# A four-layer graph network on 8 cores: two stack transfers of the first head issued ahead of the wait for the keys' low part

## The chip, the cores and the metric
The kernel runs on the 8 cores of one Trainium2 chip. Each core works on two of the 16 graphs and holds all the weights; nothing is exchanged between cores. The metric is the device time in microseconds of the slowest core.

## What is computed
`x` is 16 graphs of 512 nodes with 256 features, `adj` the 16 adjacency matrices of 512 by 512. Four layers follow each other, each with a layer norm and a relu ahead of it and a residual sum behind it. Layers 0 and 2 are attention by sums (a score is a leaky relu of s_i + s_j), layers 1 and 3 are attention by dot products with 8 heads of 32 features. The change touches only these two. Cut to what matters:

```python
q = heads(x @ Wq); k = heads(x @ Wk); v = heads(x @ Wv)
scores = jnp.einsum('bhnd,bhmd->bhnm', q, k) / sqrt_dk
scores = jnp.where(mask, scores, -jnp.inf)
attn = jax.nn.softmax(scores, axis=-1)
out = jnp.einsum('bhnm,bhmd->bhnd', attn, v)
# layer 1: x = x + relu(out) @ Wo
# layer 3: x = x + gate * h + (1 - gate) * out, gate = sigmoid([out, h] @ Wg.T + bg), h = relu(layernorm(x))
```

## The kernel before
A step is a tuple of a kind, a number v and further numbers. v runs from 0 to 7: v // 2 is the layer, v % 2 the graph. A table written by hand (`TABLE`) puts all steps in one order; each engine walks its own copy of it, in which kinds are moved later or earlier by a few places (`DELAY`). Each engine does its steps strictly in that order, and waits on semaphores for what a step needs. `done(event, step)` is the count at which an event of a step has come.

In layers 1 and 3 (v = 2, 3, 6, 7) scores are made from operands of reduced precision, so queries and keys are cut into a high and a low part. Per v and per half b of the heads (four heads each) this goes so:

- `qk v b 0` (queries) and `qk v b 1` (keys): PE makes 128 x 512 numbers in a bank of `pmisc` (L1048). ScalarE copies them, rounded, into `split` (L624, event `hi_ready`). VectorE writes the remainder beside them (L787, event `lo_ready`). `split` has four slots: 0 high queries, 1 low queries, 2 high keys, 3 low keys.
- SP carries `split` into `stack[b]` (L478 to L490). For each of 4 heads it issues three transfers of 32 partitions x 2 slots x 512 numbers, 128 KB each. They fill rows 0 to 31 with slots 0 and 2 (high, high), rows 32 to 63 with slots 0 and 3 (high queries, low keys), and rows 64 to 95 with slots 1 and 2 (low queries, high keys). A matmul over these 96 rows gives the three products in one go. All twelve transfers of a (v, b) are issued back to back on SP's queue.
- `sc v n`: PE's matmul L1078 makes one score tile of 128 x 512. The first tile of a head waits until the three transfers of that head have landed (`stacked[b][head]` at the value of `stacks(v, b)`). Tiles come in the order head 0, 0, 1, 1, 2, 2, 3, 3, and again for the other half of the rows.
- VectorE adds the mask and takes the row's minimum (L832), ScalarE exponentiates (L696), PE transposes (`tr`, L1085), ScalarE or VectorE moves the transposed tile out (L705, L426), PE multiplies by the values (`pv`, L1112).

The next `qk` steps may overwrite `split` only when all transfers that read it have landed (`split_free`). SP waits on `scores_made` (L485) before it overwrites `stack[b]`, until the last score step that read the old contents is made.

Around the first score of v = 6, PE's order is: `qk 6 0 0`, `qk 6 0 1`, `rb 3 1` (L1119), `pv 3 3` (L1112), `y 3 0` (L1126), `sc 6 0`, `sc 6 1`, `y 3 1` (L1126).

Of the kernel before, what the change touches and what calls it, by code (L numbers as in the profile page):

```python
# [45 lines left out]
def graph(v):  # L46
    return v % 2
# [171 lines left out]
def users(*kinds):  # L219
    return [s for s in ORDER if s[0] in kinds]  # L220
# [45 lines left out]
def unpack(n):  # L266

    return n // 16, 2 * ((n // 8) % 2) + n % 2, (n % 8) // 2
# [7 lines left out]
def build(nc, x_in, adj_in, w0, w0t, a12_in, wq1, wk1, wv1, wo1, w2, w2t, a_cols_in, wq3, wk3, wv3, wg3, bg, out):  # L276
    with ExitStack() as ctx:
# [6 lines left out]
        def sem(name):  # L284
            return ctx.enter_context(nc.semaphore(name))
# [67 lines left out]
        S = {e: sem("s_" + e) for e in sorted(TOTAL)}  # L353
# [26 lines left out]
        def done(event, step):  # L380

            return COUNT[event, step]
# [56 lines left out]
        @block.sync  # L439
        def _(sp):  # L440
            def load_x(g):
                for j in range(2):
                    half = x_in[g, 2 * P * j:2 * P * (j + 1), :].rearrange("(t p) d -> p t d", p=P)
                    sp.dma_start(x[g][:, 2 * j:2 * j + 2, :], half).then_inc(x_loaded[g][j], 16)

            def load_w(dst, src, loaded):
                sp.dma_start(dst, src.rearrange("(c p) n -> p c n", p=P)).then_inc(loaded, 16)

            def load_adj(g):
                sp.dma_start(adj[g].rearrange("p (t n) -> p t n", t=NT),  # L450
                             adj_in[g, :, :].rearrange("(t p) n -> p t n", p=P)).then_inc(adj_loaded[g], 16)

            load_x(0)
            load_w(w0t_s, w0t, w0t_loaded)
            load_w(a12[:, :, :], a12_in, w0t_loaded)
            load_w(w0_s[:, :, 0:D], w0, w0_loaded)
            load_x(1)
            load_adj(0)
            load_adj(1)
            for name, src in (("q1", wq1), ("k1", wk1), ("v1", wv1)):  # L460
                load_w(w_s[name][:, :, :], src, w_loaded[1])
            load_w(w_s["o1"][:, :, :], wo1, w_loaded[1])
            load_w(w2t_s, w2t, w_loaded[2])
            load_w(w_s["2"][:, :, :], w2, w_loaded[2])
            sp.dma_start(a_cols[:, :, :], a_cols_in).then_inc(w_loaded[2], 16)
            for name, src in (("q3", wq3), ("k3", wk3), ("v3", wv3)):
                load_w(w_s[name][:, :, :], src, w_loaded[3])

            sp.dma_start(rb[0:3, 0:D], bg.rearrange("(a n) -> a n", a=1).broadcast_to([3, D])).then_inc(bg_loaded, 16)

            def do(step):
                kind, v = step[0], step[1]
                g = graph(v)
                if kind == "qk" and step[3] == 1:

                    b = step[2]
                    sp.wait_ge(S["hi_ready"], done("hi_ready", step))
                    sp.sem_inc(carried, 1)  # L478
                    sp.wait_ge(S["lo_ready"], done("lo_ready", step))
                    sp.sem_inc(carried, 1)  # L480
                    last = [s for s in users("sc") if unpack(s[2])[0] == b and PLACE[s] < PLACE[step]]
                    if last:

                        sp.wait_ge(S["scores_made"], done("scores_made", last[-1]))
                    for head in range(4):  # L485
                        for r, (first, apart) in enumerate(((0, 2), (0, 3), (1, 1))):
                            rows_h = slice(32 * head, 32 * head + 32)
                            sp.dma_start(stack[b][32 * r:32 * r + 32, :, head, :].bitcast(F32),
                                         split[rows_h, first:first + apart + 1:apart, :].bitcast(F32))\
                                .then_inc(stacked[b][head], 16)  # L490
                    if (v, b) == (3, 1):

                        load_w(wg_s, wg3, wg_loaded)
                if kind == "gate":
                    j = step[2]
                    sp.wait_ge(S["y_ready"], done("y_ready", step))
                    half = out[g, 2 * P * j:2 * P * (j + 1), :].rearrange("(t p) d -> p t d", p=P)
                    sp.dma_start(half, hn[g][:, 2 * j:2 * j + 2, :]).then_inc(out_stored, 16)

            Walk("sp").run(do)  # L500

            sp.wait_ge(out_stored, 16 * len(users("gate")))
# [718 lines left out]
```

## Time and profile before
| what | value |
| --- | --- |
| median of 3 runs | 321.16 us (320.78 to 321.7) |
| profiled execution | 319.95 us |
| span of its slowest core (core 6) | 318.1 us |
| spans of the other cores | 316.3 to 317.5 us |
| mean granted TensorE clock, by core | 0.990 to 0.997 of full speed |
| DMA | 20.68 MB in 14,890 packets |

The span goes from the first to the last instruction of a core. All rows are of core 6 where no other core is named. In the rows, PE is the matmul, PEld its weight load, DVE VectorE, ACT ScalarE, POOL GpSimd, SPq the queue on which SP issues transfers. "L488" is line 488 of the kernel.

### The profile page before, as it was taken

To read this page: it belongs to the slowest core of one execution; us is meant where nothing else is said; L and a number is where in the kernel's file an instruction comes from. 1 tells how busy PE (TensorE), PEld (TensorE's weight loads), DVE (VectorE), ACT (ScalarE), POOL (GpSimd) and SP (SyncE) were. 2 spreads that over 40 slices of the span, in tenths; PEclk is the share of its full clock that TensorE was granted. 3 is DMA by queue.
4 is the path that set the end of the run, shared out by engine and by line. 5 is a ranking of instruction groups with operands and counts; after the bars stand their busy time and mean duration, and the time that the engine had idled before them with its cause. 6 is when DMAs were issued, how large, how long until landed. Compare 5 with 4: busy or idle time off the path is not lost.

```text
span 318.1 us, 7504 instructions; the slowest of 8 cores (316.3 to 318.1 us)
## 1 busy us (share of the span) xinstructions
PE 294.5 (93%) x2678; PEld 224.5 (71%) x2678; DVE 250.7 (79%) x626; ACT 226.3 (71%) x535; POOL 61.0 (19%) x112
## 2 busy tenths in 40 slices
PE   6899787999999999899989899999996999999993
PEld 6478656577677677799855677579875667878772
DVE  2788947999986978899995589888979659965734
ACT  1278343999988689946787178993898869897721
POOL 1200100230000105537700011535851000000000
PEclk9799999999999999999999999999999999999998
DMA  6990004435350091000000720035000080910001
GB/s 158 287 301 17 0 1 108 93 83 117 70 130 4 14 189 64 2 2 4 3 2 0 152 48 3 0 83 120 2 2 3 7 190 3 198 35 3 33 2 66
DMA packets 14890, 20.68 MB, mean 65 GB/s; under 512 B 2307, under 2 KB 7686, under 8 KB 14854
## 3 DMA queue, kind: packets, MB, share of 16 engines
q1 hardware_dynamic: 14854, 20.20, 26.2%
q8 instruction: 22, 0.36, 0.5%
q14 instruction: 14, 0.11, 0.1%
HBM read 6.56 MB, written 1.05 MB: 24 GB/s over the span
## 4 chain that ended last, share of the span: by engine, by line
PE 77%; ACT 7%; DVE 5%; POOL 4%; issue 3%; DMA 2%; SPq 1%; POOLq 0%; DVEq 0%; ACTq 0%
PE ptrans L1085 15%; PE pmisc L1048 9%; PE pscore L1078 8%; PE pout L1112 8%; PE pmisc L1040 7%; PE pmisc L1093 5%; PE ptrans L1182 5%; PE pmisc L1163 4%; ACT probs L696 3%; PE pmisc L1154 2%; PE pmisc L1011 2%; PE pmisc L1022 2%; PE pscore L1154 2%; PE pscore L1171 2%; PE pmisc L1126 2%
## 5 line engine op out<-in xcount | busy, mean ns | idle before, releaser
L696 ACT ACTIVATE probs<-probs,shift 128x512 f32<-128x512 f32 x128 | 91.5, 718 | 10.3 <-DVE shift L832 10.1
L832 DVE CUSTOM_DVE_ANT_0 probs<-pscore,mask 128x512 f32<-128x512 f32 x128 | 84.0, 686 | 15.5 <-issue 10.5
L1085 PE MATMUL ptrans<-ident,probs 128*128 128x128 f32 x544 | 78.4, 275 | 7.2 <-ACT probs_t L705 4.7
L1085 PEld LDWEIGHTS ptrans<-ident,probs 128*128 128x128 f32 x544 | 63.2, 141 | 26.8 <-ACT probs L696 10.1
L705 ACT ACTIVATE probs_t<-ptrans 128x512 f32<-128x512 f32 x94 | 54.2, 594 | 11.0 <-PE ptrans L1085 10.0
L1078 PE MATMUL pscore<-stack 96*128 96x512 f32 x128 | 53.1, 466 | 0.8 <-DMA stack<-split 0.4
L530 POOL TENSOR_TENSOR rstd<-vare,power 128x4 f32<-128x4 f32 x8 | 8.1, 1014 | 128.2 <-DVE vare L777 128.2
L1112 PE MATMUL pout<-probs_t,val 128*32 128x256 f32 x512 | 30.7, 382 | 0.0
L902 DVE SCALAR_TENSOR_TENSOR edges<-pscore,steep_sj,edge_t 128x512 bf16<-128x512 f32 x40 | 27.0, 742 | 1.5 <-PE pscore L1171 1.0
L1078 PEld LDWEIGHTS pscore<-stack 96*128 96x128 f32 x128 | 22.2, 190 | 6.3 <-issue 3.1
L1182 PE MATMUL ptrans<-part,edges 128*128 128x66 bf16 x768 | 25.7, 193 | 0.4 <-ACT part L662 0.4
L426 DVE COPY probs_t<-ptrans 128x512 f32<-128x512 f32 x34 | 23.2, 686 | 3.5 <-PE ptrans L1085 3.2
L1182 PEld LDWEIGHTS ptrans<-part,edges 128*128 128x128 bf16 x768 | 24.6, 97 | 1.8 <-issue 1.0
L696 ACT ACTIVATION_READ_ACCUMULATOR probs<-probs,shift 128x1 f32 x128 | 24.9, 195 | 0.0
L1112 PEld LDWEIGHTS pout<-probs_t,val 128*32 128x32 f32 x512 | 15.1, 109 | 11.7 <-issue 2.4
L787 DVE TENSOR_TENSOR split<-pmisc,split 128x512 fp32r<-128x512 f32 x16 | 11.0, 689 | 10.8 <-ACT split L624 10.6
L1093 PE MATMUL pmisc<-val,vx 128*128 128x256 f32 x64 | 15.3, 383 | 4.4 <-DVE split L787 1.6
L1093 PEld LDWEIGHTS pmisc<-val,vx 128*128 128x128 f32 x64 | 11.6, 189 | 6.8 <-issue 2.5
L609 ACT ACTIVATE ht<-pmisc 128x512 f32<-128x512 f32 x16 | 9.2, 597 | 9.3 <-PE pmisc L1011 9.1
L662 ACT ACTIVATE part<-ptrans 128x264 f32<-128x264 f32 x16 | 6.3, 394 | 12.7 <-PE ptrans L1182 12.7
L769 DVE BATCH_NORM_STATS2 bn<-x 128x6 f32<-128x256 f32 x32 | 11.4, 413 | 5.0 <-DMA x<-in_x 5.0
L624 ACT ACTIVATE split<-pmisc 128x512 fp32r<-128x512 f32 x16 | 9.5, 593 | 8.1 <-PE pmisc L1048 8.1
(139 smaller groups left out, 480.3 us busy)
## 6 DMA issues: line engine op xcount, KB each, us to landing
stack<-split SPq DMA_DIRECT2D x96, 128.0 KB, 2.4
probs_t<-in_adj SPq DMA_DIRECT2D x2, 1024.0 KB, 11.8
x<-in_x SPq DMA_DIRECT2D x4, 256.0 KB, 4.9
result<-hn SPq DMA_DIRECT2D x4, 256.0 KB, 2.2
w_v<-in_wv SPq DMA_DIRECT2D x2, 256.0 KB, 8.5
w_qk<-in_wg SPq DMA_DIRECT2D x1, 512.0 KB, 4.2
ot<-in_w0t SPq DMA_DIRECT2D x1, 256.0 KB, 4.4
w_s<-in_w SPq DMA_DIRECT2D x1, 256.0 KB, 5.4
```

What stands on the lines that cost most here:

```text
L426: return copy(dst, bank[:, :].rearrange("p (c q) -> p c q", c=NT))
L696: sc.activation(buf[:, :], buf[:, :], ACT.Exp, scale=-1.0, bias=shift[g][:, step[2]:step[2] + 1], accum_out=sums[g][:, b, t, head:head + 1 ...
L705: move_probs_t(act, step, lambda o, i: sc.activation(o, i, ACT.Copy))\
L832: vec.tensor_tensor_reduce(out=probs[turn(step, SCORES) % RING][:, :], in0=pscore[turn(step, SCORE_BANKS) % 3][:, :], in1=mask[g][:, t, :] ...
L902: ins = vec.scalar_tensor_tensor(out=dst[:, t, :], in0=row[:, :], scalar=steep_sj[g][:, t, h:h + 1], in1=edge_t[g][:, t, :], op0=ALU.is_lt ...
L1040: last = mm(bank[:, D * k:D * k + D], hts[:, c, P * t:P * t + P], wv[:, c, :], start=c == 0, stop=c == DC - 1)
L1048: last = mm(bank[:, :], wp[:, c, P * b:P * b + P], hts[:, c, :], start=c == 0, stop=c == DC - 1)
L1078: mm(score_bank(step)[:, :], stack[b][:, 0, head, P * t:P * t + P], stack[b][:, 1, head, :], start=True, stop=True).then_inc(S["scores_mad ...
L1085: last = nc.tensor.transpose(dst[:, P * c:P * c + P], src[:, P * c:P * c + P], ident[:, :])
L1093: last = mm(bank[:, 0:D], src[:, c, :], val[g][:, c, 0:D], start=c == 0, stop=c == NT - 1)
L1112: last = mm(pout[32 * head:32 * head + 32, 2 * P * half:2 * P * (half + 1)], val[g][:, c, col:col + DK], src[:, head, c, :], start=c == 0, ...
L1182: last = mm(dst[:, 2 * XW * t:2 * XW * (t + 1)], src[:, c, P * t:P * t + P], part3[k][:, c, h, :], start=n == 0, stop=n == 3 * NT - 1)
```

## The change
Before, SP waited for the low part of the keys and then issued twelve transfers, per head in the order of rows 0, 1, 2 of the stack (32 partitions each). Now it waits first for the low part of the queries, then for the old scores, issues head 0's rows 0 and 2, which hold nothing of the low keys, waits for the low part of the keys, and issues head 0's row 1 and the nine transfers of the other heads, whose order is 0, 2, 1 as well. The same twelve transfers are issued.

```diff
                     sp.wait_ge(S["hi_ready"], done("hi_ready", step))
                     sp.sem_inc(carried, 1)
-                    sp.wait_ge(S["lo_ready"], done("lo_ready", step))
+                    sp.wait_ge(S["lo_ready"], done("lo_ready", ("qk", v, b, 0)))
                     sp.sem_inc(carried, 1)
                     last = [s for s in users("sc") if unpack(s[2])[0] == b and PLACE[s] < PLACE[step]]
                     if last:
 
                         sp.wait_ge(S["scores_made"], done("scores_made", last[-1]))
                     for head in range(4):
-                        for r, (first, apart) in enumerate(((0, 2), (0, 3), (1, 1))):
+                        for r, first, apart in ((0, 0, 2), (2, 1, 1), (1, 0, 3)):
+                            if (head, r) == (0, 1):
+
+                                sp.wait_ge(S["lo_ready"], done("lo_ready", step))
                             rows_h = slice(32 * head, 32 * head + 32)
                             sp.dma_start(stack[b][32 * r:32 * r + 32, :, head, :].bitcast(F32),
                                          split[rows_h, first:first + apart + 1:apart, :].bitcast(F32))\
                                 .then_inc(stacked[b][head], 16)
```

## Rows read from the trace of the kernel before

**Rows 1.** Page: span; busy time, share and instructions of PE; the chain's shares.
```profile
span 318.1 us, 7504 instructions; the slowest of 8 cores (316.3 to 318.1 us)
...
PE 294.5 (93%) x2678; PEld 224.5 (71%) x2678; DVE 250.7 (79%) x626; ACT 226.3 (71%) x535; POOL 61.0 (19%) x112
...
PE 77%; ACT 7%; DVE 5%; POOL 4%; issue 3%; DMA 2%; SPq 1%; POOLq 0%; DVEq 0%; ACTq 0%
```

**Rows 2.** Waits of SP's queue: for whom, us in total, times, longest.
```profile
SPq L478 <- ACT split L624: 182.3, 8, 56.3
...
SPq L480 <- DVE split L787: 7.5, 8, 1.4
```

**Rows 3.** Tile stack: issues (ns min/median/max), who waited for transfers, time to landing.
```profile
L488 SPq DMA_DIRECT2D stack<-split x96: 585/598/2123, 49.7 to 276.3; - x96
...
  PE pscore L1078: 0.4, 1
...
DMA to landing us min/median/max: 2.3/2.4/4.3
```

**Rows 4.** Timeline from 172 to 181: start, us, work, idle before and releaser.
```profile
172.91 0.69 DVE L787 TENSOR_TENSOR split<-pmisc,split 128x512 fp32r<-128x512 f32 x1 [2.59 <-ACT split L624]
...
177.08 1.97 PE L1126 MATMUL pmisc<-w_o,ot 128*128 128x256 f32 x8 [0.91 <-DVE ot L860]
179.08 0.69 DVE L868 TENSOR_TENSOR x<-pmisc,x 128x512 f32<-128x512 f32 x1 [2.15 <-PE pmisc L1126]
...
179.43 0.73 PE L1078 MATMUL pscore<-stack 96*128 96x512 f32 x2 [0.38 <-DMA stack<-split]
...
180.11 0.69 DVE L832 CUSTOM_DVE_ANT_0 probs<-pscore,mask 128x512 f32<-128x512 f32 x1 [0.33 <-PE pscore L1078]
```

**Rows 5.** Chain that ended last, in order of time: start, us, what.
```profile
173.89 0.60 ACT split L624
...
174.62 0.70 DVE split L787
...
175.40 0.59 SPq L488
...
176.04 0.98 SPq L488
...
177.06 2.33 DMA stack<-split
```

**Rows 6.** Timeline, first train (v = 2, b = 0).
```profile
56.13 0.19 PEld L1078 LDWEIGHTS pscore<-stack 96*128 96x128 f32 x1 [0.36 <-DMA stack<-split]
```

**Rows 7.** Timeline of core 0, first train: head 1's scores and the transposes behind.
```profile
54.84 0.89 PE L1078 MATMUL pscore<-stack 96*128 96x512 f32 x2 [0.32 <-DMA stack<-split]
...
56.07 0.66 PE L1085 MATMUL ptrans<-ident,probs 128*128 128x128 f32 x4 [0.35 <-ACT probs L696]
```

**Rows 8.** Timeline of core 0, second train: head 2's first score.
```profile
74.41 0.50 PE L1078 MATMUL pscore<-stack 96*128 96x512 f32 x1 [0.43 <-DMA stack<-split]
```

**Rows 9.** Timeline of core 0, first score of v = 6.
```profile
178.41 0.73 PE L1078 MATMUL pscore<-stack 96*128 96x512 f32 x2 [0.31 <-DMA stack<-split]
```

**Rows 10.** Spans and granted clocks by core.
```profile
core 0: 317.5 us, clock 0.997
...
core 6: 318.1 us, clock 0.990
```

**Rows 11.** Timeline of ScalarE from 194 to 197.
```profile
194.52 0.72 ACT L696 ACTIVATE probs<-probs,shift 128x512 f32<-128x512 f32 x1 [0.78 <-DVE shift L832]
...
196.59 0.60 ACT L619 ACTIVATE val<-pmisc 128x512 f32<-128x512 f32 x1 [0.22 <-PE pmisc L1040]
```

**Rows 12.** Chain of core 0, first train: its fourth issue.
```profile
50.10 1.59 SPq L488
```

**Rows 13.** Windows: length, busy time by engine, PE clock, DMA share, GB/s.
```profile
175.50:177.00 1.50, 0.68 (x16) 0.13 (x4) 0.69 (x1) 0.00 (x0) 0.00 (x0) 1.00 0.24 51
...
179.00:181.00 2.00, 1.62 (x8) 1.38 (x8) 1.59 (x4) 0.16 (x1) 0.00 (x0) 1.00 0.93 202
```

## The prediction, made before the changed kernel was run
> **What bounds the kernel now.** I read the page first: PE is busy 93% of a span of 318.1 us [rows 1]. The chain that ended last agrees: 77% of it is PE, 2% is DMA and 1% is SP's queue [rows 1]. So the stack transfers are all but hidden, and the change can earn only what PE still waits for them. The second view is what SP waits for [rows 2]. Eight times (four layer-graph numbers v = 2, 3, 6, 7 by two halves b) it waits at L478 for the high part of the keys, which ScalarE writes, and then at L480 for the low part, which VectorE writes. The second wait is 7.5 us over eight times, 0.94 us each and 1.4 us at most. SP then issues twelve transfers: the summary of the tile `stack` gives 96 of them, about 0.6 us each to issue and 2.4 us from issue to landing [rows 3]. Call the twelve a train. The same view has the ceiling: on the slowest core, core 6, PE's matmuls waited for a stack transfer once, for 0.4 us [rows 3]. (Weight loads wait more often, but they run beside the matmul ahead of them, so I go by the matmuls.)
>
> Where that is stands in the timeline: the first score of graph 0 of the last layer (v = 6) starts at 179.43 after 0.38 us of idle PE [rows 4]. The chain in order of time leads back from there: landing, third issue's start, second issue, first issue, VectorE's low part, ScalarE's high part [rows 5]. It is the only train that stands on core 6's chain.
>
> **What the change does to one train.** Before, SP does: wait for high, wait for low, 12 issues in the order 0, 1, 2 of the rows of the stack. After: wait for high, wait for the low part of the *queries* (`qk` step with last number 0), the wait for `scores_made`, two issues (row 0: high with high; row 2: low queries with high keys), wait for the low keys, third issue (row 1), then nine more. Nothing is added to the DMA engines: 12 transfers of 128 KB before and after. Added are eight waits on SP, one a train. The low part of the queries ended at 173.60 (172.91 + 0.69) [rows 4] and the high part of the keys at 174.49 (173.89 + 0.60) [rows 5], so that the wait is over when SP comes to it. Even if it were not, VectorE does queries before keys, so SP could never stand there longer than it stands at L480 today. The wait for `scores_made` moves ahead of two issues. It has no row among SP's waits [rows 2], and the last score that read the old stack lies far back, so I cost it at nothing. The time of an added wait that is already met has no row of its own: it is at most the 0.08 us between the end of VectorE's low part and the first issue behind L480, in which such a wait is crossed [rows 5], and I take nothing (below, head 0 has 0.5 us to spare).
>
> For the train of v = 6, b = 0:
> - First issue now 175.40, that is 0.08 after the low part's end at 175.32 [rows 5]. With the same 0.08 behind the high part's end, 174.57. It comes 0.83 us earlier.
> - Issues one and two then run 0.59 + 0.04 + 0.60 + 0.04, to 175.84. The low part's wait has ended by then (175.4 at the latest, the first issue's old start), so the third follows at once. The second issue took 0.98 instead of 0.6 here [rows 5]. If that stays, the third starts at 176.22.
> - Its landing takes 2.33 [rows 5]: 178.17 to 178.55, and 179.39 before.
>
> So head 0 is there 0.84 to 1.22 us earlier, and that is a bound on the gain, not the gain. **What is late next is PE itself:** its eight matmuls of L1126 run from 177.08 for 1.97 us, to 179.05 [rows 4]. The score starts at 179.05 instead of 179.43, and 0.38 us is the gain. VectorE takes nearly all of it on: it starts on the first score at 180.11, that is 0.68 after the score's start, after 0.33 of idle time. With the score at 179.05 this would be 179.73, and its own step from 179.08 keeps it to 179.77: 0.34 earlier [rows 4]. PE's next matmuls don't need it. Term: 0.34 to 0.38.
>
> All four heads shift with the train, since the issues behind are back to back. But heads 1 to 3 of this train made nobody wait on core 6 [rows 3], so that is worth nothing here.
>
> **The other seven trains.** For the first (v = 2, b = 0), on core 6 only a weight load waited, 0.36 us [rows 6]. On core 0 PE's matmuls waited there 0.32 us for head 1. The row behind it tells what that is worth. PE's next transposes start at 56.07, after a wait of their own of 0.35 us, when ScalarE's exponential of the *first* score is out, and the first score was not late [rows 7]. So the hole in front of the scores becomes a hole behind them: gain 0. For the second train (v = 2, b = 1) core 0 waited 0.43 us at 74.41 for head 2, and more PE work follows without a wait, so there 0.43 is gained; core 6 has no such row, its one wait being that of v = 6 [rows 3, 8]. The trains of v = 3, of v = 7 and of v = 6, b = 1 show no PE idle for a transfer: gain 0.
>
> **Sum.** Core 6, the slowest: 0.38 + 0 = 0.38 us of its 318.1. Core 0: 0.31 (same place as core 6's [rows 9]) + 0.43 = 0.74 of its 317.5. Core 6 stays the slowest, with 317.7 to 316.8 [rows 10]. The profiled execution took 319.95 us, 1.8 beside its span, and would take 319.6. It is 0.4% under the median of the runs, 321.16. From the median: 321.16 - 0.38 = 320.8.
>
> **Does the 0.38 reach the end?** The next narrow place is where ScalarE takes over the chain: at 196.59 it had waited 0.22 us for PE and then works on [rows 11]. If what it did before that is not moved as well, only 0.22 comes through. But its exponential at 194.52 had itself waited 0.78 us for VectorE, which works on PE's scores [rows 11], so it moves too. I take 0.38, with 0.22 as the near bound.
>
> **Rivals.**
> 1. *Nothing arrives* (time 321.0 to 321.2, I write 321.1). Either the gain is eaten in ScalarE's stretch, or the landing does not follow the issue: the second issue's 0.98 could belong to a moment and not to a place in the train. Against the second: even the late case above lands 0.5 us ahead of PE's 179.05. For it: 0.38 us is small, and some 120 us of the chain lie behind the place, with a wait of 0.22 us already in sight. Chance 0.22.
> 2. *The long issue lands on head 0* (slower). In this kernel single issues take up to 2.12 us instead of 0.6 [rows 3]. Core 0's first train has one of 1.59 at its fourth place [rows 12]. They look like a queue that is full: while a train runs, the DMA engines are 93% busy and move 202 GB/s, so 128 KB (131,072 bytes) take 0.65 us to move, and 0.64 to issue (0.60 and a gap of 0.04) [rows 13]. If the changed order brings one of 2.12 to the first two places of the train of v = 6, the third starts at 175.84 + 1.52 = 177.36, lands at 179.69 and the score starts at 179.73: 0.30 later than now, so 321.16 + 0.30 = 321.5. It turns at an excess of 0.88 us (from where PE waits again) and costs against before from 1.22. Against it: that train had at most 0.38 of excess, and its queue is empty when it starts (51 GB/s in its first 1.5 us [rows 13]). To be slower by over 0.3% it would need an issue of 2.8 us, longer than any in the rows, or a second place. Chance 0.10, of which 0.04 beyond 0.3%.
> The Trainium skill, page "SBUF — State Buffer", section "Door 1: The DMA port swizzle", says that a transfer over 32 partitions reaches 8 of 16 ports, some 218 GB/s. That is an estimate of 0.60 us for 128 KB, less than the 0.64 between issues. By that rule no queue fills and this rival has no ground. The rows, with 202 GB/s and issues of up to 2.12 us, speak for a small backlog, and I keep it.
> 3. *More comes in than on core 6* (faster). If in the timed runs a core like core 0 is the last, its waits count: 0.31 + 0.43 + 0.32 = 1.06 if the first train's wait is gained after all: 321.16 - 1.06 = 320.1. Over 0.3% (0.96 us, about what a measurement of this kernel can tell from no change) needs all three. For it: cores 0 and 6 lie only 0.6 us apart [rows 10]. Against it: the wait behind the scores [rows 7]. Chance 0.13, of which 0.10 beyond 0.3%.
> 4. *The change does nothing that it says*: excluded, if the high keys are ready before the low, as in all eight waits at L480 [rows 2].
>
> **How the numbers follow.** Forecast 320.8 with 0.55; rival 1 321.1 with 0.22; rival 2 321.5 with 0.10; rival 3 320.1 with 0.13. Within 0.3% of 321.16 means 320.2 to 322.1. Faster than that: the 0.10 of rival 3. Slower: the 0.04 of rival 2, rounded up to 0.05. Same: the rest, 0.85. The range goes from rival 3's end to a little over rival 2's: 320.1 to 321.6.
>
> **What would show it.** (a) SP's wait at the new line for low keys should shrink from 0.94 us each to 0 to 0.2, since two issues take 1.23. (b) The first issue of v = 6, b = 0 should come 0.1 behind ScalarE's high part, and the twelve take about as long as before. (c) No PE idle for a stack transfer ahead of the first score of v = 6; that score follows L1126 at once. (d) In the first train, PE's idle moves to the transposes behind, with their start unmoved. (e) The span of core 6 is shorter by 0.2 to 0.4. The forecast is wrong if PE still waits there for a transfer, or if the cores gain more than 0.7 us.

## The result and the profile after

| | before | after |
| --- | --- | --- |
| median of 6 runs each, us | 320.91 (320.51 to 321.7) | 319.78 (319.35 to 319.93) |
| ratio after / before | | 0.9961, 95% interval 0.9948 to 0.9973 |
| profiled execution, us | 319.95 | 319.75 |
| span of its slowest core, us | 318.1 (core 6) | 318.0 (core 1) |
| spans of its other cores, us | 316.3 to 317.5 | 315.8 to 317.1 |

The ratio is worth 1.25 us of 320.91 (0.87 to 1.67). The change is faster, by three times the forecast 0.38, and 319.78 lies under the range's low end of 320.1. Of the 1.02 us between the forecast 320.8 and 319.78, 0.25 is the base: the forecast stood on 321.16, the median of three runs, and six give 320.91. Every ratio here is formed from fast runs alone (in a few others the cores of one die show a lower granted clock and take 7 to 14% longer), so it is not exactly the quotient of the two medians. All rows of after are of core 1, its slowest, where no other core is named; lines behind the edit are 3 higher than before.

The page of after, as in [rows 1]:

```profile
span 318.0 us, 7504 instructions; the slowest of 8 cores (315.8 to 318.0 us)
PE 294.8 (93%) x2678; PEld 225.4 (71%) x2678; DVE 250.5 (79%) x626; ACT 226.4 (71%) x535; POOL 61.1 (19%) x112
```

It looks like no change at all: span against span, 0.1 us. But the two slowest cores aren't the same core, and the profiled execution of before was itself 0.6 us under the fastest of before's six timed runs (320.51). I come back to this below.

What SP's queue waits for in after (us in total, times, longest), against [rows 2]:

```profile
SPq L478 <- ACT split L627: 190.2, 8, 57.2
...
SPq L491 <- PE pscore L1081: 1.2, 2, 0.6
```

The wait for the low keys, 7.5 us before, has no row any more. A row for the old scores (`scores_made`) has appeared. It holds no train up: on core 1 the first issue of each of the eight trains starts 0.15 to 0.18 behind the end of the high keys (49.90 behind 49.72, 66.42 behind 66.26, 175.26 behind 175.11, 267.97 behind 267.82).

The summary of the tile `stack` in after, against [rows 3]:

```profile
L491 SPq DMA_DIRECT2D stack<-split x96: 585/586/1979, 49.9 to 274.9; - x96
...
  PEld pscore L1081: 0.2, 1
...
DMA to landing us min/median/max: 2.3/2.4/4.1
```

Issue and landing cost what they did. The row for PE's matmuls is gone on core 1. It is gone on six of eight cores; cores 2 and 3 still wait 0.40 and 0.23 at v = 6. Before, every core had such waits, from 0.32 us in all on core 7 to 1.06 on core 0.

The timeline of after around the first score of v = 6, against [rows 4, 5]:

```profile
174.51 0.60 ACT L627 ACTIVATE split<-pmisc 128x512 fp32r<-128x512 f32 x1 [1.12 <-PE pmisc L1051]
175.24 0.69 DVE L790 TENSOR_TENSOR split<-pmisc,split 128x512 fp32r<-128x512 f32 x1 [1.02 <-ACT split L627]
...
177.70 1.97 PE L1129 MATMUL pmisc<-w_o,ot 128*128 128x256 f32 x8 [0.91 <-DVE ot L863]
...
179.46 0.73 PE L1081 MATMUL pscore<-stack 96*128 96x512 f32 x2
```

No idle time of PE's matmuls is listed ahead of the score any more. The number to see is the distance between the starts: 179.46 - 177.70 = 1.76 us, and 179.43 - 177.08 = 2.35 before. That is 0.59 less, although the idle row said 0.38 [rows 4]. The eight matmuls were recorded as ending at 179.05, but the score in after starts before such an end: ends are modelled, and an idle time counted from them is too short, by 0.2 or more here. The shortest such distance is 1.61 us, on core 5 of after. By it the score of core 1 is still 0.15 late, and that of core 6 before was 0.74 late (2.35 - 1.61).

**Where the 0.8 us are.** Every trace has the same 2,678 matmuls on PE, so I numbered them and compared start to start over stretches. This table is computed from the starts in the traces, over all eight cores; places are given in before's time on core 6.

| stretch of PE | before, mean (longest) | after, mean (longest) | gain, mean |
| --- | --- | --- | --- |
| 58.0 to 65.4, behind the first train | 7.41 (7.64) | 7.32 (7.34) | 0.09 |
| 74.4 to 79.7, heads 2 and 3 of the second train | 5.61 (6.08) | 5.19 (5.19) | 0.42 |
| 177.6 to 182.6, first score of v = 6 | 4.81 (5.02) | 4.61 (5.04) | 0.20 |
| 249.1 to 257.4, v = 7, b = 0 | 8.23 (8.26) | 8.16 (8.16) | 0.07 |
| 101st matmul to the last | 286.86 (287.38) | 286.06 (286.54) | 0.80 |

The four stretches make 0.78 of the 0.80. Outside them, each piece between the 101st matmul and the last takes the same mean time in before and in after, within 0.02 us. The largest of the four is not the one I priced. And core 6, from which I priced, was the one that lost most at v = 6: its stretch is the longest, 5.02. In the second train, core 0 before and core 1 after show how the time went. Core 0 of before, PE only:

```profile
72.04 0.60 PE L1011 MATMUL pmisc<-ident,hn 128*128 128x128 f32 x4
...
76.40 0.19 PEld L1078 LDWEIGHTS pscore<-stack 96*128 96x128 f32 x1 [0.17 <-DMA stack<-split]
...
76.74 1.88 PE L1048 MATMUL pmisc<-ht,w_qk 128*128 128x512 f32 x4
```

Core 1 of after:

```profile
74.54 0.60 PE L1014 MATMUL pmisc<-ident,hn 128*128 128x128 f32 x4
...
78.33 1.88 PE L1051 MATMUL pmisc<-ht,w_qk 128*128 128x512 f32 x4
```

The same PE work takes 4.70 us on core 0 before, and 3.79 after. On core 6 before it took 3.95 (73.73 to 77.68): also 0.16 too long, though no wait of a matmul is listed there. So my "core 6 has no such row" [rows 3, 8] was not "core 6 loses nothing".

**Which core is last** is drawn in the first layer. Windows from 7 to 25 us (columns as in [rows 13]), core 6 of before, then core 1 of after:

```profile
7.00:25.00 18.00, 16.73 (x70) 11.56 (x71) 13.45 (x42) 9.22 (x22) 2.73 (x6) 0.91 0.91 277
```

```profile
7.00:25.00 18.00, 16.94 (x67) 11.70 (x68) 13.35 (x44) 8.51 (x19) 2.73 (x6) 0.81 0.90 281
```

Granted clocks of 0.91 and 0.81 go with 70 and 67 matmuls in that window. Core 0 of before, with 1.00, made 80. The core that gets least there is late before the first transfer in question: PE's 101st matmul starts at 25.89 on core 6 of before, where the earliest core has 23.71, and at 26.72 on core 1 of after, where the earliest has 24.14. That is why span against span says 0.1 us.

### The profile page after: what moved, and what is told of

Same layout as the page of the kernel before. It is cut to its first block, busy times and chain, and to the rows that moved or that the text cites. A ratio compares the mean times of both kernels' runs of the same rounds, so it can differ in the third digit from the quotient of the medians.

```text
span 318.0 us, 7504 instructions; the slowest of 8 cores (315.8 to 318.0 us)
## 1 busy us (share of the span) xinstructions
PE 294.8 (93%) x2678; PEld 225.4 (71%) x2678; DVE 250.5 (79%) x626; ACT 226.4 (71%) x535; POOL 61.1 (19%) x112
## 4 chain that ended last, share of the span: by engine, by line
PE 66%; ACT 6%; DVE 3%; POOL 3%; issue 2%; POOLq 0%; ACTq 0%; DVEq 0%
PE ptrans L1088 15%; PE pout L1115 8%; PE pscore L1081 8%; PE pmisc L1051 8%; PE pmisc L1043 6%; PE ptrans L1185 5%; PE pmisc L1166 4%; ACT probs L699 3%; PE pmisc L1157 2%; PE pmisc L1129 2%; PE pscore L1157 2%; PE pscore L1174 2%; ACT probs_t L708 2%; PE pmisc L1014 1%; PE pmisc L1057 1%
```

## The experiments

Each kernel beside the kernel before, timed on one chip. The first four ran together, the last four together. `early` marks for which trains the change is made.

**1. The order alone.** All twelve issues stay behind the low keys; only their order is the new one.

```diff
-                        for r, (first, apart) in enumerate(((0, 2), (0, 3), (1, 1))):
+                        for r, first, apart in ((0, 0, 2), (2, 1, 1), (1, 0, 3)):
```

> Only the order of a head's three transfers is changed (rows 0, 2, 1 instead of 0, 1, 2); all twelve still wait for the keys' low part. Theory A (the earlier start of the train is the cause): the same as before, within 0.2 us, PE's waits for the stack as before. Rival B (the order of the three, or the different spacing of reads of split, is worth something by itself): faster by 0.5 us or more.

Measured: 320.13 against 320.51, ratio 1.0002 (0.9984 to 1.0021). The stretches are 7.44, 5.31, 4.77 and 8.21, against 7.41, 5.61, 4.81 and 8.23 before, and matmul 101 to the last takes 286.55 against 286.86. So the order is worth no time that shows; the interval leaves room for 0.5 us. It also tells how much one profile scatters where nothing bears on a stretch: the second train's 5.61 and 5.31 differ by 0.3. Averaged over the kernels that leave the start and the bytes of a train alone (this one among them; left out is v = 6 of experiment 6), its stretch costs 7.41, 5.47 and 4.84. These are better values for before than its one profile, and with them the four gains of the table make 0.67 instead of 0.78. In the second train this kernel's 5.31 is the lowest of the five that enter (5.43 to 5.61 the others), so that a share of the order of 0.1 to 0.2 there is not excluded.

**2. The second train alone** (v = 2, b = 1).

```diff
+                    early = (v, b) == (2, 1)
-                    sp.wait_ge(S["lo_ready"], done("lo_ready", step))
+                    sp.wait_ge(S["lo_ready"], done("lo_ready", ("qk", v, b, 0) if early else step))
...
-                        for r, (first, apart) in enumerate(((0, 2), (0, 3), (1, 1))):
+                        for r, first, apart in ((0, 0, 2), (2, 1, 1), (1, 0, 3)) if early else ((0, 0, 2), (1, 0, 3), (2, 1, 1)):
+                            if early and (head, r) == (0, 1):
+                                sp.wait_ge(S["lo_ready"], done("lo_ready", step))
```

> Only the second train (v = 2, b = 1) starts ahead of the wait, the one whose wait for the low part was the longest (1.4 us). Theory A (most of the gain is here: in the two profiled executions the PE stretch over the last scores of this train and the next query projection shrank by 0.45 us in the median core, up to 1 us): faster by 0.5 to 0.9 us, that is more than half of the whole change's 1.1. Rival B (the gain is at v = 6, as predicted): under 0.2 us.

Measured: 320.08 against 320.51, ratio 0.9998 (0.9982 to 1.0015). The 0.5 to 0.9 us that I expected did not come: the interval allows 0.58 at most, and the timing can't tell 0.3 us. The trace can. The stretch of the second train is 5.19 on all eight cores, the same number as in after; the first train's stays at 7.43 and that of v = 7 at 8.23. So the second train's gain comes with its own edit and is 0.28 (from 5.47) to 0.42. The stretch of v = 6, which this kernel leaves alone, had one bad case, on core 5:

```profile
178.98 0.73 PE L1081 MATMUL pscore<-stack 96*128 96x512 f32 x2 [1.55 <-DMA stack<-split]
```

This is a wait of 1.55 us where the train is unchanged. Head 0's third transfer took 3.88 us from issue to landing instead of 2.33, and a DMA transfer of another kind lay in that time; the last section says which. A single core of a single execution is a weak base.

**3. The train of v = 6, b = 0 alone**: the same edit with `early = (v, b) == (6, 0)`.

> Only the train of v = 6, b = 0 starts ahead of the wait, the place of the forecast. Theory A: 0.2 to 0.4 us faster (0.19 in the median core of the two profiled executions, 0.38 by the forecast), the second issue of the train still long. Rival B (it carries the whole change): 1 us faster.

Measured: 320.16 against 320.51, ratio 0.9993 (0.9981 to 1.0005). The stretch of v = 6 is 4.70 on average (longest 5.04), the second train's 5.47. The one place that I had priced gives 0.14 to 0.24 us on the mean core (from 4.84, to 4.70 here and 4.60 in after and its second run), not 0.38.

**4. The first train alone**: `early = (v, b) == (2, 0)`.

> Only the first train (v = 2, b = 0) starts ahead of the wait. Forecast: 0, since the transposes behind wait for the first exponential anyway. Rival C: the whole train ends 0.75 us earlier and so lets ScalarE overwrite split earlier for the next queries, which on three of eight cores waited for that (0.28 to 0.41 us): up to 0.3 us faster, and the spread between cores after the next query projection gone.

Measured: 320.78 against 320.51, ratio 1.0004 (0.9984 to 1.0023). The stretch behind the first train is 7.33 (longest 7.34) as in after, and the others stay at 5.55, 4.83 and 8.24. The wait for the scores themselves did move behind them, as I had said: on core 3 of before, then of after, in the timelines:

```profile
55.75 0.73 PE L1078 MATMUL pscore<-stack 96*128 96x512 f32 x2 [0.79 <-DMA stack<-split]
56.51 0.66 PE L1085 MATMUL ptrans<-ident,probs 128*128 128x128 f32 x4
...
59.61 0.60 ACT L624 ACTIVATE split<-pmisc 128x512 fp32r<-128x512 f32 x1 [0.41 <-DMA stack<-split]
```

```profile
53.80 1.05 PE L1081 MATMUL pscore<-stack 96*128 96x512 f32 x3
...
56.16 0.66 PE L1088 MATMUL ptrans<-ident,probs 128*128 128x128 f32 x4 [0.35 <-ACT probs L699]
...
58.76 0.58 ACT L627 ACTIVATE split<-pmisc 128x512 fp32r<-128x512 f32 x1
```

The hole of 0.79 ahead of the scores becomes one of 0.35 ahead of the transposes. But the last row of each fence is what the prediction did not look for: ScalarE may write the next high part into `split` only when the train has landed. Before, it stood 0.41 us for that on core 3, 0.28 on core 2 and 0.29 on core 5. With the earlier train this is gone. It is the first train's 0.09 on the mean core.

**5. The changed kernel again**, on another chip, beside the next three.

> The changed kernel once more, on the same chip as the other kernels of this call. Theory A (each core gets 0.8 us shorter behind the first layer, as the two profiled executions have it, and the slowest core with it): 0.5 to 1.0 us faster than before. Rival B (the 1.25 us of the first comparison are all the change's): 1.1 us or more.

Measured: 319.31 against 320.22, ratio 0.997 (0.9948 to 0.9992), 0.96 us. Stretches 7.32, 5.18, 4.58, 8.15, and 286.09 from matmul 101 on. Over the timed executions (29 of before, 11 of this) the mean of all cores' spans went from 317.32 to 316.67, by 0.65, and the mean of the slowest core's span from 318.48 to 317.64, by 0.84. So about 0.65 to 0.8 arrives on the mean core, and the slowest core gets it too. The same mean over all cores and executions is 0.12 longer for the order alone, 0.21 shorter for the second train alone, 0.11 shorter for v = 6 alone and 0.24 longer for the first train alone, each with a standard error of about 0.1. The parts, timed one by one, do not add up to the whole; that they do is shown by the traces alone.

**6. The second train later.** The kernel before, in which SP also waits for a later score ahead of this train, so that it starts at 67.82 on core 0 instead of 65.31 (1.8 us later, as 0.7 of the difference is there at the 101st matmul already).

```diff
+                    if (v, b) == (2, 1):
+                        later = [s for s in ORDERS["dve"][ORDERS["dve"].index(step):] if s[0] == "sc"][1]
+                        sp.wait_ge(S["scores_moved"], done("scores_moved", later))
```

> The kernel before, but the second train (v = 2, b = 1) starts only when VectorE has taken the second score after the low part, 1.3 to 1.8 us later. Measures what a shift of this train costs: by theory A (PE waits for heads 2 and 3 there in most cores already) PE loses 1.0 us or more at head 1 or 2, so slower by 1 to 2 us. Rival (those waits are beside other waits): under 0.3 us. It also tells whether the long issue sits at a moment or at a place of the train: by moment it moves from the 7th issue to the 4th or 5th, by place it stays at the 7th.

Measured: 322.31 against 320.22, ratio 1.0071 (1.0042 to 1.01), 2.3 us slower. The stretch of heads 2 and 3 goes from 5.61 to 6.52, and matmul 101 to the last to 288.56, 1.7 more than before. Of these, 0.9 are in that stretch and 0.5 just ahead of it. Some 0.35 are at v = 6, which this kernel leaves alone: cores 0 and 7 had there the long wait that core 5 had in experiment 2. The timeline of core 0:

```profile
72.78 0.73 PE L1081 MATMUL pscore<-stack 96*128 96x512 f32 x2 [0.20 <-DMA stack<-split]
...
76.26 0.50 PE L1081 MATMUL pscore<-stack 96*128 96x512 f32 x1 [0.97 <-DMA stack<-split]
```

The start of this train sets the time: it has no cover on this side. Later costs most of what it is late (1.4 of 1.8), and 0.8 earlier brings 0.3 to 0.4: all eight cores then come to 5.19, and nothing is left to win in this stretch by a transfer that is earlier still.

**7. Half the bytes**, for the question of what the long issues are. In v = 3, 6 and 7 the transfers carry 256 of the 512 columns; the other half of `stack` keeps old numbers.

```diff
-                            sp.dma_start(stack[b][32 * r:32 * r + 32, :, head, :].bitcast(F32),
-                                         split[rows_h, first:first + apart + 1:apart, :].bitcast(F32))\
+                            cols = N if v == 2 else N // 2
+                            sp.dma_start(stack[b][32 * r:32 * r + 32, :, head, 0:cols].bitcast(F32),
+                                         split[rows_h, first:first + apart + 1:apart, 0:cols].bitcast(F32))\
```

> The kernel before, but in the trains of v = 3, 6, 7 each transfer carries 256 of the 512 columns (the rest of the stack keeps older numbers, so the scores of these layers are not the reference's). If long issues come from a backlog in the DMA queue, the trains of v = 3 and 6 have none at all any more, and those of v = 2 still have theirs. If they come from something else, at least one in two of the trains v = 3, b = 0 and v = 6, b = 1 keeps an issue of over 0.8 us. Time: 0 to 0.5 us faster.

Measured: 320.05 against 320.22, ratio 0.9994 (0.9973 to 1.0015). The summary of the tile, the timeline of core 0 in the train of v = 6, b = 1, and the window ahead of it:

```profile
L489 SPq DMA_DIRECT2D stack<-split x96: 585/597/1754, 49.4 to 275.2; - x96
```

```profile
212.05 1.70 SPq L489 DMA_DIRECT2D stack<-split  x1
```

```profile
210.50:212.00 1.50, 1.50 (x15) 1.21 (x14) 1.50 (x4) 1.50 (x4) 0.00 (x0) 1.00 0.44 93
```

An issue costs the same with half the bytes, and the long one is still there, 1.70 us with the DMA engines 44% busy and moving 93 GB/s just ahead of it. It is there on all eight cores in this train. A backlog of bytes can't be its cause. (The landing is shorter: at v = 6 the score follows head 0's third issue by 2.1 us instead of 2.4, and matmul 101 to the last takes 286.24.)

**8. The third issue of head 0 by ScalarE.** The kernel after, in which the transfer that needs the low keys is issued from ScalarE's queue at v = 6, b = 0 (behind its `rb` step) and left out of SP's.

```diff
-                            if (head, r) == (0, 1):
-
+                            if (head, r) == (0, 1) and (v, b) == (6, 0):
+                                continue
+                            if (head, r) == (0, 1) or ((v, b) == (6, 0) and (head, r) == (1, 0)):
                                 sp.wait_ge(S["lo_ready"], done("lo_ready", step))
...
+                        act.dma_start(stack[0][32:64, :, 0, :].bitcast(F32),
+                                      split[0:32, 0:4:3, :].bitcast(F32)).then_inc(stacked[0][0], 16)
```

> The changed kernel, but the third transfer of head 0 of v = 6 is issued by ScalarE, which idles there, while SP issues the first two. If what is left of PE's wait at the first score of v = 6 (0.0 to 0.6 us) comes from SP's long second issue standing ahead of the third, it is gone or halved: 0.1 to 0.3 us less than the changed kernel in that stretch. If it comes from the DMA engines, it stays.

Measured: 319.29 against 320.22, ratio 0.9972 (0.9953 to 0.9991), and 319.31 for the changed kernel beside it. The stretch of v = 6 falls to 4.37 (longest 4.41) from 4.58, on all eight cores. Core 2, timeline:

```profile
173.78 0.71 ACTq L719 DMA_DIRECT2D stack<-split  x1
...
175.43 1.97 PE L1137 MATMUL pmisc<-w_o,ot 128*128 128x256 f32 x8 [0.91 <-DVE ot L871]
...
177.04 0.82 PE L1089 MATMUL pscore<-stack 96*128 96x512 f32 x2
```

Core 2 of after waits at this place behind a long second issue; its chain in order of time:

```profile
173.47 0.59 SPq L491
...
174.10 1.74 SPq L491
...
175.89 2.34 DMA stack<-split
...
178.27 0.73 PE pscore L1081 x2
```

Starts of the eight matmuls and the score lie 1.61 us apart with ScalarE's issue, and 2.36 on core 2 of after (175.91 to 178.27). So head 0's wait is gone where it does not stand behind the long issue. The mean span over all cores is 316.43, 0.25 under the changed kernel's (standard error 0.09); the time of the slowest core is the same within what this timing tells. It beats before, and I can't call it better than after.

## Why the prediction was wrong, step by step

- **The direction** was right, and so was what bounds the kernel: PE, not the queue, and only what PE waits for a transfer can be won. Of what the prediction said would show it, (a) and (d) came out. Of (c), PE's idle row is gone on six cores of eight, but the score follows L1129 in the shortest time, 1.61 us, on core 5 alone. Waiting for the low keys costs SP at most 0.12 us a train on core 1.
- **"The other seven trains: gain 0" on core 6** is the step that failed. I took the list of waits of the slowest core for the list of losses. The second train gives 0.28 to 0.42 us on the mean core, more than the place I priced; the first gives 0.09 through the release of `split`, the train of v = 7, b = 0 another 0.07. Experiments 2, 4 and 6 show the first two. No run has the 0.07 alone: the stretch takes 8.15 or 8.16 in the three kernels with the whole change and 8.21 to 8.24 in the six others that move full bytes.
- **"Core 6 stays the slowest".** That core 6 was last came from the draw of the first layer, and its stack waits (0.38 in all) were among the smallest, where core 0 had 1.06. What counts is the mean over cores. Rival 3 named this with 0.13, but asked for all of core 0's waits, the first train's too. The mean needs no such luck. Against the mean of after (286.06 from matmul 101 on), the cores of before are 0.37 to 1.31 us longer, core 6 by 0.69.
- **The 0.38 at v = 6, "what is late next is PE itself",** failed too. It mixes two errors that partly cancel. The idle row understates the wait: by the shortest distance the score was 0.74 late on core 6, and PE could have taken it at 178.69 (177.08 + 1.61), 0.36 ahead of the recorded end at 179.05. Against that, head 0 did not come 0.84 to 1.22 us earlier, because the second issue grew longer. Counted from the start of L1129 (L1126 before), its third issue starts 0.02 ahead on core 6 of before, 0.65 ahead on core 1 of after, and 0.02 ahead on core 2 of after. So on seven of the eight cores of after the transfers still come last, by 0.15 to 0.75 us. From L1129 to the score the mean goes from 2.14 to 1.93. Mean gain 0.20 to 0.24.
- **"If that stays"**, of the second issue's 0.98: rival 1's sentence that it "could belong to a moment and not to a place in the train" was the better guess. On core 6 before, it ends at 177.02, 0.06 ahead of L1126; on core 2 of after it takes 1.74 and ends at 175.84, 0.07 ahead of L1129. The train came earlier and the end stayed. The last section shows what stands at that moment. Experiment 8, which takes head 0 off that queue, recovers 0.21 us.
- **"Does the 0.38 reach the end?"** It does: the sum over the four stretches, 0.78, is found whole from the 101st matmul to the last (0.80). Rival 1's ScalarE wait [rows 11] took nothing. Its other half, the moment, did.
- **Rival 2**, the long issue on head 0, came in part. In after the second issue takes 1.11 to 1.74 us on seven cores, where it took 0.98 at most before. On cores 2 and 3 the score stands 2.36 and 2.19 behind L1129, longer than on the same cores of before (2.21 and 2.03). What did not come is a slower kernel. Its turning point of 0.88 was counted from the modelled end and lies near 0.4: with an excess of 0.51 core 1 is 0.15 late. Its ground, a small backlog, fell with experiment 7. The Trainium skill, page "SBUF — State Buffer", section "Door 1: The DMA port swizzle", gives 218 GB/s for 32 partitions, by which I had estimated that no queue fills. The long issue at 93 GB/s shows that it needs no full queue; it does not show that none ever fills.
- **The added waits** were taken at nothing. In the chain of core 2 of after a met wait is 0.02 and 0.05 behind it, and the first issue comes 0.15 behind the high part instead of 0.08: 0.07 a train. It shows nowhere in the time: in the second train all cores come to 5.19, and at v = 6 the second issue ends by the moment, not by its start.
- **What stays open**: the two timed gains are 1.25 (0.87 to 1.67) and 0.96 us (0.26 to 1.67), the traces and the mean of the core spans say 0.65 to 0.8. The second interval holds this, the first just does not. The six runs of before give 320.91, its 35 and 33 later ones 320.51 and 320.22. I could not place the few tenths between them.

## What to carry to other kernels

Read the waits on all cores, not on the slowest: which core is last can be decided elsewhere, and an edit is worth its mean over them. Price a wait by the distance between the starts of two instructions around it, held against the core where that distance is shortest; this also shows losses too small to be listed. And where a train of transfers stands on one queue, ask of every train what its first and its last transfer release, buffers too, since moving the first moves them all. Where a wait or an issue is longer than its like, look at what else the DMA queues of the profile carry in that time.

## What was not expected of the hardware

One issue in some trains takes 0.8 to 2.3 us instead of 0.6, on every core. It belongs to a moment in the kernel's progress. In the second train, the chain of core 0 of before, then the timeline of core 3 of after, and of core 0 with the second train later (experiment 6):

```profile
69.15 2.14 SPq L488
```

```profile
69.11 2.01 SPq L491 DMA_DIRECT2D stack<-split  x1
...
72.12 0.60 PE L1014 MATMUL pmisc<-ident,hn 128*128 128x128 f32 x4
```

```profile
70.38 1.45 SPq L491 DMA_DIRECT2D stack<-split  x1
...
73.34 0.60 PE L1014 MATMUL pmisc<-ident,hn 128*128 128x128 f32 x4
```

It is the 7th, the 9th and the 5th of twelve, with trains that start at 65.31, 64.01 and 67.82. Yet it starts 2.89, 3.01 and 2.96 us ahead of the same matmul of PE (72.04, 72.12, 73.34). In the second train this helps the change: head 2's first issues pass ahead of the moment. At v = 6 it eats part of the gain. Neither the bytes (experiment 7) nor the place in the train decides it.

What stands at that moment is in the traces: a transfer of 16 KB on another DMA queue, whose kind the profile calls "instruction". The page of before has 22 of them on core 6:

```profile
q8 instruction: 22, 0.36, 0.5%
```

In the three rows above it starts at 69.26, 69.09 and 70.54, that is 2.78, 3.03 and 2.80 us ahead of the matmul. I take it to be PE's own code, because it comes with PE's count: one after about every 254 of PE's instructions, its waits included, and the third after 690 to 723 of them on every core of all ten kernels. I counted, from the same traces, what stands beside SP's issues:

| SP's issues of `stack`, ten kernels, eight cores | number | over 0.8 us |
| --- | --- | --- |
| beside a 16 KB transfer on q8 | 496 | 328 |
| beside an 8 KB instruction transfer on q14 only | 129 | 12 |
| beside neither | 7047 | 0 |

The long issues of the first line end, in the median, 0.38 us behind the end of that transfer. At v = 6 the second issue of after starts 1.8 us ahead of L1129. On seven cores the transfer had begun 0.02 to 0.18 us ahead of it, and the issue ended 0.4 behind the transfer's end. On core 5 the transfer began later, the third issue was the long one (0.89), and the score was on time. The three bad cases at v = 6 (experiments 2 and 6) had it 0.8 to 1.2 us behind the start of L1129 instead of 1.3 to 2.0 ahead, beside the landing, and head 0 took 3.9 to 4.1 us from its third issue to the score instead of 2.4. One core of experiment 3 had it as late and no wait.

This is a coincidence in time over all traces, not an experiment: no kernel here moves these transfers. How one holds the other stays open, too. ScalarE's issue of experiment 8 ran beside the same transfer on all eight cores and took 0.70 to 0.71 us.
